# Attention plus sorted experts on eight cores: score operands laid out contiguously, keys evicted by VectorE, Wup sorted on the chip

### What does this kernel compute?

```python
xn  = layernorm(x)                                   # x: 65536 rows of 1024
q   = xn @ Wq + bq                                   # 16 heads of 64; q and k are then rotated (rope) by position
kv  = (xn @ Wdown + bdown) @ Wup + bup               # latent 256; per head 64 k, then 64 v
att = softmax(einsum('bthd,btgd->bthg', q, k) / 8)   # per token: 16 heads by 16 heads
att_out = einsum('bthg,btgd->bthd', att, v).reshape(...) @ Wout + bout
ffn = xn + expert[argmax(xn @ gate_w.T)](xn)         # 8 experts of 1024 x 1024
out = x + att_out + ffn
```

### Which lines change?

The evictions of queries and keys write groups of 4 tokens side by side: column (g, c, t) for token group g, head pair c and token t, instead of (c, t, g). A score product then reads 32 adjacent columns of one head parity as its stationary operand, and two stretches of 32 adjacent columns as its moving one; each product of 64 by 64 is split into two of 32 by 64, placed by tile_position. Keys go from PSUM to SBUF by VectorE tensor_tensor (bias added, unscaled) instead of two ScalarE activations per unit, and the factor 1/8 moves into the exp. The partitions of V8 follow the new order of score columns, so its load is eight DMAs per half tile instead of two. Wup comes by one DMA in whole rows into the buffer X4, and VectorE copies it into WupK and WupV in four operations; the load of tile 4 of x waits for them. The masks are built in the new order.

```diff
--- before.py
+++ after.py
@@ -149,7 +149,6 @@
     GT = s1("GT", [128, 128], BF16)
     bqc = s1("bqc", [128, 8], F32)
     bkr = s1("bkr", [128, 8], F32)
-    bk8 = s1("bk8", [128, 8], F32)
     bdc = s1("bdc", [128, 2], F32)
     BNS = s1("BNS", [128, 24], F32)
     MV = s1("MV", [128, 4], F32)
@@ -164,6 +163,8 @@
     XO = {r: s1(f"X{r}", [128, 2*D], F32) for r in (2, 3, 4, 0, 1)}
     X = [XO[r] for r in range(XR)]
 
+    WU = X[4][:, :].bitcast(BF16)
+
     GW = Kx[1][0:8, 0:2048].bitcast(F32)
     GWh, GWl = Qx[1][0:8, 0:D], Qx[1][0:8, D:2*D]
     p1.close()
@@ -182,9 +183,9 @@
     U = unit_numbers(NT)
     sem = lambda name: E(nc.semaphore(name))
     s_c = sem("const_step"); s_id = sem("identity_done"); s_mk = sem("masks_done"); s_const = sem("const_done"); s_mkst = sem("mask_stored")
-    s_wq = [sem(f"wq_loaded{j}") for j in range(4)]; s_wdn = sem("wdown_loaded"); s_wuk = sem("wupk_loaded"); s_wuv = sem("wupv_loaded")
+    s_wq = [sem(f"wq_loaded{j}") for j in range(4)]; s_wdn = sem("wdown_loaded"); s_wup = sem("wup_loaded"); s_wuk = sem("wupk_sorted"); s_wuv = sem("wupv_sorted")
     s_wo = sem("wout_loaded"); s_bias = sem("bias_loaded"); s_gf = sem("gate_loaded"); s_brow = sem("bout_rows_loaded"); s_bv = sem("v_bias_rows_loaded")
-    s_bk8 = sem("bk8_done"); s_gt = sem("gate_split"); s_gtt = sem("gate_transposed"); s_gte = sem("gate_T_evacuated"); s_x = [sem(f"x_loaded{r}") for r in range(XR)]
+    s_gt = sem("gate_split"); s_gtt = sem("gate_transposed"); s_gte = sem("gate_T_evacuated"); s_x = [sem(f"x_loaded{r}") for r in range(XR)]
     s_bn = sem("bn_done"); s_mv = sem("mean_var_done"); s_lv = sem("ln_var_done"); s_rs = sem("rstd_done"); s_xn = sem("xn_done"); s_xa = sem("x_plus_xn"); s_xs = sem("xsum_done")
     s_hi = sem("hi_done"); s_lo = sem("lo_done")
     s_his = [sem(f"hi_stored{h}") for h in range(2)]
@@ -213,11 +214,11 @@
         return m if k >= 3 and m < 64 else None
 
 
-    def q_cols(b, grp):
-        return Qx[b][0:68, :].rearrange("p (x g) -> p g x", g=64)[:, grp]
+    def q_cols(b, par, grp):
+        return Qx[b][0:68, par*2048+grp*32:par*2048+grp*32+32]
 
     def k_cols(b, grp):
-        return Kx[b][0:68, :].rearrange("p (o c t g) -> p g t o c", o=2, c=8, t=4)[:, grp]
+        return Kx[b][0:68, :].rearrange("p (o g x) -> p g o x", o=2, g=64)[:, grp]
 
 
 
@@ -263,10 +264,7 @@
 
         load_wq(0)
         load_wq(1)
-        wup = Wup_d.rearrange("(k p) (c o u d) -> k p u o c d", p=128, o=2, u=2, d=64)
-        for kc in range(2):
-            g.dma_start(WupK[:, kc*D:(kc+1)*D].rearrange("p (h d) -> p h d", d=64),
-                        Wup_d.rearrange("(k p) (h u d) -> k p u h d", p=128, u=2, d=64)[kc, :, 0]).then_inc(s_wuk, 16)
+        g.dma_start(WU.rearrange("p (k f) -> p k f", k=2), Wup_d.rearrange("(k p) f -> p k f", p=128)).then_inc(s_wup, 16)
         load_wq(2)
         load_wq(3)
 
@@ -301,15 +299,11 @@
 
         lo(0, 0)
         lo(0, 1)
-        for kc in range(2):
-            for par in range(2):
-                g.dma_start(WupV[:, kc*D+par*512:kc*D+par*512+512].rearrange("p (c d) -> p c d", d=64),
-                            wup[kc, :, 1, par]).then_inc(s_wuv, 16)
         g.wait_ge(s_c, 2)
         g.affine_select(out=mkQ, in_=mkQ, compare_op=ALU.not_equal, fill=0.0,
-                        base=0, pattern=[[0, 8], [-1, 4], [0, 64]], channel_multiplier=1)
+                        base=0, pattern=[[0, 512], [-1, 4]], channel_multiplier=1)
         g.affine_select(out=mkK, in_=mkK, compare_op=ALU.not_equal, fill=1.0,
-                        base=0, pattern=[[0, 8], [-1, 4], [0, 64]], channel_multiplier=1).then_inc(s_mk, 1)
+                        base=0, pattern=[[0, 512], [-1, 4]], channel_multiplier=1).then_inc(s_mk, 1)
         g.dma_start(WoutS[:, :].rearrange("p (k f) -> p k f", k=8),
                     Wout_d.rearrange("(k p) f -> p k f", p=128)).then_inc(s_wo, 16)
         for h in range(2):
@@ -374,6 +368,9 @@
         def load_x(i):
             if i >= XR:
                 sy.wait_ge(s_o1[i % XR], 32*(i//XR))
+            if i == 4:
+                sy.wait_ge(s_wuk, 2)
+                sy.wait_ge(s_wuv, 2)
             sy.dma_start(X[i % XR][:, :].rearrange("p (h f) -> p h f", f=D),
                          x_d[i*TT:(i+1)*TT, :].rearrange("(h p) f -> p h f", p=128)).then_inc(s_x[i % XR], 16)
 
@@ -458,7 +455,7 @@
                         u = U["V" + str(2*h + j), i]
                         sy.wait_ge(s_df[u % 3], u//3 + 1)
                     if i >= 2:
-                        sy.wait_ge(s_v8[h], 32*(i-1))
+                        sy.wait_ge(s_v8[h], 128*(i-1))
                     sy.dma_start(v_d[b, h*128:(h+1)*128, :], VST[h][:, :]).then_inc(s_vst[h], 16)
                     if h == 0:
                         sy.wait_ge(s_kmv, 16*(i+1))
@@ -469,9 +466,10 @@
                     if i >= 2:
                         sy.wait_ge(s_av, 4*(i-1))
                     for o in range(2):
-                        sy.dma_start(V8[b][o][o*64:o*64+64, h*1024:(h+1)*1024].rearrange("p (g d) -> p g d", d=64),
-                                     v_d[b, h*128:(h+1)*128, :].rearrange(
-                                         "(g o t) (q d) -> o (t q) g d", o=2, t=4, d=64)[o]).then_inc(s_v8[h], 16)
+                        for t4 in range(4):
+                            sy.dma_start(V8[b][o][o*64+t4:o*64+64:4, h*1024:(h+1)*1024].rearrange("p (g d) -> p g d", d=64),
+                                         v_d[b, h*128:(h+1)*128, :].rearrange(
+                                             "(g o t) (q d) -> o t q g d", o=2, t=4, d=64)[o, t4]).then_inc(s_v8[h], 16)
             if k == NT - 1:
                 sy.wait_ge(s_dense, U["V3", k] + 1)
                 load_we(2)
@@ -556,7 +554,7 @@
             u = U["lat", i]
             t.wait_ge(s_df[u % 3], u//3 + 1)
             if i == 0:
-                t.wait_ge(s_wuk, 32)
+                t.wait_ge(s_wuk, 2)
             for c in (2*j, 2*j + 1):
                 for kc in range(2):
                     last = t.matmul(db[:, (c % 2)*TT:(c % 2)*TT+TT], WupK[:, kc*D+c*128:kc*D+(c+1)*128],
@@ -567,7 +565,7 @@
             db = bank(U["V" + str(j), i])
             h, par = j//2, j % 2
             if i == 0:
-                t.wait_ge(s_wuv, 64)
+                t.wait_ge(s_wuv, 2)
             for kc in range(2):
                 last = t.matmul(db[:, :], latT[:, kc*TT+h*128:kc*TT+(h+1)*128],
                                 WupV[:, kc*D+par*512:kc*D+par*512+512], start=(kc == 0), stop=(kc == 1))
@@ -597,8 +595,11 @@
                 for o in range(2):
                     for a2 in range(2):
                         grp = q*16 + blk*4 + a2*2 + o
-                        last = t.matmul(SB[n % 2][a2*64:a2*64+64, blk*128+o*64:blk*128+o*64+64],
-                                        q_cols(i % 2, grp), k_cols(i % 2, grp), start=True, stop=True)
+                        for par in range(2):
+                            rows = a2*64 + par*32
+                            last = t.matmul(SB[n % 2][rows:rows+32, blk*128+o*64:blk*128+o*64+64],
+                                            q_cols(i % 2, par, grp), k_cols(i % 2, grp), start=True, stop=True,
+                                            tile_position=(0, rows))
             last.then_inc(s_smm, 1)
 
         def p_transposes(n):
@@ -615,7 +616,7 @@
             i, q = n//4, n % 4
             t.wait_ge(s_ptev, n + 1)
             if q % 2 == 0:
-                t.wait_ge(s_v8[q//2], 32*(i+1))
+                t.wait_ge(s_v8[q//2], 128*(i+1))
             if n == 0:
                 t.wait_ge(s_v0, 1)
             if n:
@@ -822,20 +823,6 @@
             a.wait_ge(s_dense, u + 1)
             a.copy(SC[:, 32*i:32*i+32], DB[u % 3][:, 0:32]).then_inc(s_df[u % 3], 1)
 
-        def k_evac(i, j):
-            u = U["K" + str(j), i]
-            a.wait_ge(s_dense, u + 1)
-            if i >= 2 and j == 0:
-                a.wait_ge(s_smm, 4*(i-1))
-            if i < 2 and j == 0:
-                a.wait_ge(s_mkst, 96)
-                a.wait_ge(s_bk8, 1)
-            for c in (2*j, 2*j + 1):
-                last = a.activation(Kx[i % 2][:, c*TT:(c+1)*TT].rearrange("p (t g) -> p t g", t=4),
-                                    DB[u % 3][:, (c % 2)*TT:(c % 2)*TT+TT].rearrange("p (g t) -> p t g", t=4),
-                                    AF.Identity, bias=bk8[:, c:c+1], scale=0.125)
-            last.then_inc(s_df[u % 3], 1)
-
         def numbers(b):
             a.wait_ge(s_he, b + 1)
             for s in range(8):
@@ -856,7 +843,7 @@
             a.wait_ge(s_sub, n + 1)
             if n >= 3:
                 a.wait_ge(s_pt, n - 2)
-            a.activation(Pb[n % 3][:, :], SB[n % 2][:, :], AF.Exp).then_inc(s_exp, 1)
+            a.activation(Pb[n % 3][:, :], SB[n % 2][:, :], AF.Exp, scale=0.125).then_inc(s_exp, 1)
 
         def pt_evac(n):
             a.wait_ge(s_pt, n + 1)
@@ -882,22 +869,14 @@
                     we_evac(we_piece(k, s - 1))
```

(48 more changed lines are left out.)

### What did one profiled run look like?

How to read it: one execution, slowest core, us unless ns; L and a number is a source line. 1 busy time by engine, 2 the same in 40 slices (tenths; PEclk the granted TensorE clock), 3 DMA queues, 4 the chain that set the end, 5 groups by cost and what they waited for, 6 DMA issues and landing times.

```text
span 1469.6 us, 43511 instructions; the slowest of 8 cores (1460.7 to 1469.6 us)
## 1 busy us (share of the span) xinstructions
PE 1378.1 (94%) x15363; PEld 965.6 (66%) x15363; DVE 834.4 (57%) x1374; ACT 707.3 (48%) x1258; POOL 858.0 (58%) x558
## 2 busy tenths in 40 slices
PE   3489999999999999999999999999987789999998
PEld 2367777777777777777777777777764445555444
DVE  4256666666665666766666666666678423333333
ACT  2245566656565566566566555555533222222221
POOL 8345666656656656666556555565541256666665
PEclk9689999999999999999999999999998799999999
DMA  9946787777787877877777745444346799999997
GB/s 165 162 116 130 166 190 172 172 174 173 165 181 165 188 168 167 191 170 172 178 168 168 171 136 150 125 139 117 102 132 183 265 241 187 184 183 184 185 170 131
DMA packets 295388, 245.72 MB, mean 167 GB/s; under 512 B 223086, under 2 KB 228206, under 8 KB 295184
## 3 DMA queue, kind: packets, MB, share of 16 engines
q1 hardware_dynamic: 195824, 170.04, 40.3%
q0 software_dynamic: 96992, 72.90, 34.6%
q10 hardware_dynamic: 2368, 0.01, 0.1%
HBM read 133.01 MB, written 121.14 MB: 173 GB/s over the span
## 4 chain that ended last, share of the span: by engine, by line
PE 70%; DVE 12%; issue 7%; DMA 5%; ACT 3%; POOL 1%; DVEq 0%; ACTq 0%; SPq 0%; POOLq 0%
PE DB L527 13%; PE SB L600 10%; PE DB L583 8%; PE DB L766 8%; PE SB L766 5%; PE AVB L630 4%; PE DB L538 4%; PE DB L562 4%; PE TB L509 3%; DVE VST L985 3%; PE AVB L766 2%; DMA WupV<-Wup 2%; ACT xnT L803 2%; PE DB L572 2%; DVE NM L964 2%
## 5 line engine op out<-in xcount | busy, mean ns | idle before, releaser
L283 POOL TENSOR_TENSOR P<-P,R 128x512 bf16<-128x512 bf16 x128 | 134.3, 1049 | 450.4 <-DVE R L975 450.4
L527 PE MATMUL DB<-xnT,WqS 128*128 128x256 bf16 x2048 | 247.0, 275 | 9.4 <-DMA WqS<-Wq 6.8
L583 PE MATMUL DB<-WoutS,OST 128*128 128x512 bf16 x1024 | 248.9, 387 | 1.3 <-ACT OST L853 0.8
L527 PEld LDWEIGHTS DB<-xnT,WqS 128*128 128x128 bf16 x2048 | 196.5, 99 | 36.1 <-issue 12.8
L600 PE MATMUL SB<-Kx,Qx 68*64 68x64 bf16 x2048 | 204.7, 370 | 0.0
L600 PEld LDWEIGHTS SB<-Kx,Qx 68*64 68x64 bf16 x2048 | 179.3, 267 | 24.5 <-issue 16.1
L949 DVE TENSOR_TENSOR Qx<-DB,bqc 128x512 bf16<-128x512 f32 x128 | 88.5, 691 | 167.2 <-PE DB L527 166.7
L583 PEld LDWEIGHTS DB<-WoutS,OST 128*128 128x128 bf16 x1024 | 99.0, 100 | 112.2 <-issue 10.8
L289 POOL TENSOR_TENSOR X<-X,XN 128x1024 f32<-128x1024 f32 x64 | 166.7, 2604 | 0.0
L366 POOL DMA_INDIRECT out<-Rr,idx x71 | 113.1, 1593 | 91.1 <-DVE Rr L1152 49.9
L277 POOL TENSOR_TENSOR LO<-XN,HI 128x1024 bf16<-128x1024 f32 x64 | 146.2, 2285 | 22.4 <-ACT HI L797 22.1
(11 more groups left out here) (144 smaller groups left out, 2174.1 us busy)
## 6 DMA issues: line engine op xcount, KB each, us to landing
X<-x SPq DMA_DIRECT2D x32, 1024.0 KB, 7.3
out<-X SPq DMA_DIRECT2D x64, 512.0 KB, 4.9
xh<-HI SPq DMA_DIRECT2D x64, 256.0 KB, 3.6
vrow<-VST SPq DMA_DIRECT2D x64, 256.0 KB, 3.3
V<-vrow SPq DMA_DIRECT2D x128, 128.0 KB, 3.7
WXS<-ew POOLq DMA_DIRECT2D x64, 256.0 KB, 5.3
WeT<-WXS SPq DMA_DIRECT2D x64, 256.0 KB, 4.4
WeS<-WeT SPq DMA_DIRECT2D x64, 256.0 KB
```

The costliest lines, as they stand in the source:

```text
L283: g.tensor_tensor(p3, p3, r3, ALU.mult).then_inc(s_scl, 1)
L527: last = t.matmul(db[:, (c % 2)*TT:(c % 2)*TT+TT], WqS[:, kc*D+c*128:kc*D+(c+1)*128], xnT[i % 2][:, kc*TT:(kc+1)*TT], start=(kc == 0), sto ...
L583: last = t.matmul(db[:, :], OST[i % 2][:, c*TT+h*128:c*TT+(h+1)*128], WoutS[:, c*D+half*512:c*D+half*512+512], start=(c == 0), stop=(c == 7))
```

### How long did it take before?

| | before |
|---|---|
| time, median of 3 (lowest to highest) | 1483.33 us (1474.88 to 1488.67) |
| profiled execution: its time / its span | 1471.24 us / 1469.6 us |
| granted TensorE clock, cores | 0.967 to 0.974 |
| busy share of the span: PE, PEld, DVE, ACT, POOL | 94%, 66%, 57%, 48%, 58% |
| one tile in the stretch 400 to 1000 us | 33.3 us (1,152 query matmuls, 64 a tile) |
| all score matmuls | 2,048, in 128 steps of 16 |
| score matmuls, mean of one / their weight loads | 370 ns / 267 ns |

### What was predicted before the run?

TensorE was taken to bound the kernel while tiles are worked on; -82 us (score products), +22 us (new waits) and -3 us (start) gave -63 us, so 1420 us, range 1388 to 1452.

### Did it help?

The kernel now needs 2.8% more time.

| | before | after |
|---|---|---|
| time, median | 1475.53 us | 1522.85 us |
| ratio after/before, 95% interval | | 1.0283 (1.0222 to 1.0344) |
| span of the profiled core | 1469.6 us | 1521.2 us |
| granted TensorE clock, cores | 0.967 to 0.974 | 0.929 to 0.938 |

What follows compares the result with a forecast made beforehand.

Steps and rivals of the forecast that it cites:

- but have several us to spare: In the DMA queue's list: the V8 loads lengthen it, but with several us of slack; no cost was put in the sum.
- Score products: In each score step, 32 matmuls at about 27 ns replace 16 at 94 ns, saving 0.64 us, 82 us over all.
- allowance of 0.7 us of new waits a tile: Per tile, evictions bunched in two slots on VectorE, buffered by three PSUM banks: about 0.7 us, 22 us in all.
- Key evictions on VectorE: Four per tile, 0.69 us each, 2.8 us together; VectorE 79% full, fitting on average, with 22 us of new waits.
- Start: At kernel start, whole rows may shorten TensorE's 5.4 us wait for WupK, later query weights pushed back: about 3 us gained.
- Expert phase: The phase after the tiles: claimed to stay as it was, with no term in the sum.

### Why was the prediction wrong?

The prediction was 1420 us, 4% less than the 1483.3 us it started from; the kernel got 2.8% slower, from 1475.5 to 1522.9 us.

**The main cause.** The new order of the score columns spreads the values over every fourth partition, and their load into V8 became sixteen DMAs a tile instead of four. Issuing one took SyncE 0.59 us in the median, hardly less than the 0.65 us of a former one that carried four times as much, so the tile's V8 issues went from 2.8 to 10.2 us. SyncE issues in order, and behind those loads stand the stores of rows, the load of X, the stores of expert weights, and then the moves of odd heads and the masks, without which the next tile's first score product can't start. Its waits for landings included, SyncE's list became the longest loop of a tile: 37.1 us in the rounds that carry expert weights, where TensorE had set 33.8. Three runs fix this. With the V8 load put back to four DMAs a tile (the values then out of order, the work the same), and all else of the change kept, the kernel took 1422 us (0.964 of before). Sixteen loads a tile alone, put into the old kernel, gave a ratio of 1.027. With the same sixteen DMAs issued from ScalarE's list the changed kernel took 1447 us (0.977). The DMAs and their bytes were the same there, so traffic by itself isn't the cause.

**The step that failed.** The prediction dismissed this part in one sentence: the V8 loads lengthen the list of the DMA queue, "but have several us to spare". That was true of V8 itself: in the changed kernel TensorE is never listed as waiting for V8. It was the wrong question. What had to be asked was what stands behind the sixteen issues in the same list, and how much idle time the list had in a round: in tiles 3 to 23 of before it waited 9.5 us a tile for other engines. The V8 loads added 7.4 us of issuing; other issues in the now closer list added 1.0, and waits for landings 3.8. Together that is more than the 9.5, and the list, with 0.05 us of such waits left, set the pace.

**What made it worse.** An issuing engine with no idle time issues in a burst. Before, the move of the odd query heads was issued 9 to 12 us behind the 1 MB load of X; after, 2 to 6 us behind it, and it landed in 7.2 us instead of 3.6. The list waits for that landing: 6.0 us a tile instead of 2.4. With the V8 loads issued by ScalarE the move came 12 us or more behind the load of X again and landed in 3.9 us. TensorE, made to wait, also ran partly at the lower of its clock levels: the granted clock of the whole run fell from about 0.97 to 0.93, and a latent unit that followed a wait took 3.28 us instead of 1.92. With the V8 loads put back to four a tile, and the score products as fast, the clock was 0.961 to 0.967. That puts the clock's fall behind the waits, not ahead of them.

**Score products: right in direction, too small.** I took them from 94 to 27 ns each, 82 us in all, the pace of one stream of 64 columns. They went to 11 ns: 1.50 to 0.35 us a step, which over 128 steps would be 147 us of TensorE's time. Each group of four products now writes to the partitions 0, 32, 64 and 96. Sixteen matmuls of 256 columns take 1.76 us in the trace of before (849.41 us to the next unit at 851.17), 0.43 ns a column; at that pace 32 products of 64 columns would take 0.88 us, so in 0.35 us several ran at once. The Trainium skill, "TensorEngine Tiling (Array Packing)", section "Tiling Modes", has four independent tiles at 128x32; the trace agrees, with 44 ns for four products where one alone would need 27. How much of the fall comes from adjacent columns and how much from the four positions no run separates.

**Where that gain went, even without the V8 cost.** With the V8 loads back to four a tile the gain was 55 us (1476.7 to 1422.1), not 147 less the evictions. In tiles 3 to 23 TensorE's busy time a tile fell by 3.8 us, not by 4.6, with the clock at 0.98 instead of 1.00, and its idle time grew from 0.2 to 2.7 us. From 400 to 1000 us it was busy 183 of each 200 us, against 198 before. It waited 18 us in 600 for ScalarE's copies of transposed rows, 11 for the key mask, 7 for key evictions on VectorE, 7 and 6 for two more copies of ScalarE. With TensorE faster by 4.6 us a tile, chains that had hidden behind it came out one by one. SyncE's list was one of them even with four V8 loads: in tiles 3 to 23 it waited for other engines only 1.5 of 32.5 us a tile (before 9.5 of 33.8), the query move was issued 3 to 6 us behind the load of X and landed in 5.7 us; in the later rounds without expert weights a tile took 29.8 us. How much of the missing gain is this list's and how much the copies' no run separates. The prediction's allowance of 0.7 us of new waits a tile should have been some 2.5 us. That this sum ended near 1420 us all the same is chance: a gain too small met an allowance too small.

**Key evictions on VectorE: half of what was forecast.** The forecast put 22 us of new waits on them. Taking them off VectorE gained 11 us when the V8 loads were four (1422.1 to 1410.8 us) and nothing when they were sixteen (ratio 1.034 against 1.028, intervals overlapping). VectorE took 0.68 us for each, as forecast.

**Start: the number right, its reason not. Expert phase: right.** The start gained about 3 us up to the first score product, as forecast (profiled cores 71.7 to 68.1 us; median of eight cores 71.2 to 68.5, with 5 to 6 us between cores of one run). The forecast allowed that whole rows of Wup may arrive sooner and that later query weights are pushed back. But the first product with WupK began no earlier, at 42.95 us against 42.26; its wait was longer, 9.3 us against 5.4. The gain came behind it: waits of 2.8 and 1.5 us for query weights and of 3.0 us for WupV are gone, against 3.3 us of new ones for evictions on VectorE. The expert phase is unchanged at 288 us.

### What carries over to other kernels?

A DMA costs the engine that issues it time in its own in-order list, here some 0.3 to 0.65 us with little regard to what it carried. When a change splits a transfer, multiply that by the count, add it to the list of that engine, and ask what stands behind it and how much idle time the list has in a round; the slack of the transfer itself says little. If a layout makes one transfer into four, price the layout with it, or give the issues to an engine with idle time. And when the engine that bounds a kernel gets several us a tile faster, look through every other in-order list for the next loop, the DMA issuer's included.

### What did the hardware show that was not expected?

- Issue time hardly follows size: 0.65 us for a V8 load of 64 partitions and 128 KB, 0.59 for 16 partitions at a step of four and 32 KB, 0.45 for 16 adjacent ones; issued from ScalarE 0.62. The plain load of X with 1 MB takes 0.39.
- The Trainium skill, "DMA: Bandwidth & Descriptors", section "Issuing engines are not separate DMA queues", says that starting DMAs on several engines only saves the sequencer's time to initiate them, "which is usually small relative to the DMA itself". The traces agree with the first half: the DMAs moved to ScalarE were the same, and the kernel took 5.0% less. Small it isn't here: sixteen issues were about 10 of 37 us.
- Eleven nanoseconds for a product of 68 rows, 32 by 64 columns, against 94 ns for one of 64 by 64 with columns 64 elements apart.
